# Half of a seven-tap convolution split between ScalarE and VectorE, and moved behind the output combine

### What is the reference?

```python
xn = layernorm(x)                                   # [8, 4096, 1024]
q, k, v = split(xn @ Wqkv)                          # 8 heads of 128
tele = softmax(q . k at lags 0,1,2,4,...,4096) . v
conv = causal depthwise convolution of v, 7 taps    # conv_w [1024, 7]
low  = (elu(q)+1) @ kv / z                          # kv, z summed over the sequence
attn = xn + (tele + conv + low) @ Wo
ffn  = sigmoid(xr @ W_r.T) * (relu(xk @ W_k.T)**2 @ W_v.T)
y    = x + attn + ffn
```

### What does the change do?

Chunks 4 to 7 of the convolution are emitted after all four pas. In them ScalarE computes the products of taps 1 to 6 into two alternating tiles of `s1_rg`, and VectorE adds them to its product of tap 0. The square roots of the next stage's layernorm move from behind q chunk 4 to behind q chunk 6, and the normalization from behind k chunk 1 to behind k chunk 3. The first two sigmoid writes into `s1_rg` wait for the convolution of the stage before.

```diff
--- before.py
+++ after.py
@@ -286,6 +286,38 @@
         W("vector", conv_fn, waits=wts, inc="dve")
         convh_done[st][ch] = pl.val["dve"]
 
+    def emit_conv_head_act(st, ch, ft_pe):
+        ujd = {}
+        addd = {}
+
+        def t0_fn(e, st=st, ch=ch):
+            return e.tensor_scalar(s1_cv[:, ch, :], s1_vh[:, ch, 0:512],
+                                   s_cw[:, ch, 0:1], None, ALU.mult)
+        W("vector", t0_fn,
+          waits=[("act", qkv_evac[(st, 16 + ch)]), ("d_cv", 16 * st),
+                 ("dve", carry_ci[st])], inc="dve")
+        addd[0] = pl.val["dve"]
+        for j in range(1, 7):
+            wts = [("dve", addd[j - 2] if j >= 2 else 0), ("pe", ft_pe)]
+            if j <= 2 and ch > 4:
+                wts.append(("dve", convh_done[st][ch - 1]))
+            W("scalar", (lambda st, ch, j: lambda e: e.activation(
+                s1_rg[:, j % 2, :], s1_vh[:, ch, j:512 + j], AF.Identity,
+                scale=s_cw[:, ch, j:j + 1]))(st, ch, j), waits=wts, inc="act")
+            ujd[j] = pl.val["act"]
+
+            def add_fn(e, st=st, ch=ch, j=j):
+                if j < 6:
+                    return e.tensor_tensor(s1_cv[:, ch, :], s1_cv[:, ch, :],
+                                           s1_rg[:, j % 2, :], ALU.add)
+                cinc(e.tensor_tensor(s1_cv[:, ch, :], s1_cv[:, ch, :],
+                                     s1_rg[:, j % 2, :], ALU.add))
+                cwt(e)
+                return e.tensor_copy(carry_v[:, ch, :], s1_vh[:, ch, 512:518])
+            W("vector", add_fn, waits=[("act", ujd[j]), ("dve", addd[j - 1])], inc="dve")
+            addd[j] = pl.val["dve"]
+        convh_done[st][ch] = pl.val["dve"]
+
     def emit_ln_a(st):
         pp = st % 2
         vars_ = [0] * 4
@@ -457,7 +489,7 @@
               waits=[("pe", mm_done)] + extra, inc="act")
             qkv_evac[(st, m)] = pl.val["act"]
 
-            if m == 4 and st + 1 < NST and st + 1 < nst_lim:
+            if m == 6 and st + 1 < NST and st + 1 < nst_lim:
                 nstds = emit_ln_sqrt(st + 1, nvars)
             if m == 7:
                 W("gpsimd", (lambda st: lambda e: e.dma_start(out=q_sp[st], in_=s1_qk[:]))(st),
@@ -488,7 +520,7 @@
                     wts.append(("dve", fkadd[ch - 2]))
                 W("vector", fka_fn, waits=wts, inc="dve")
                 fkadd[ch] = pl.val["dve"]
-                if m == 9 and st + 1 < NST and st + 1 < nst_lim:
+                if m == 11 and st + 1 < NST and st + 1 < nst_lim:
                     emit_ln_norm(st + 1, nstds)
             if m == 15:
                 W("gpsimd", (lambda st: lambda e: e.dma_start(out=k_sp[st], in_=s1_qk[:]))(st),
@@ -519,6 +551,8 @@
             W("tensor", rmm_fn, waits=wts, inc="pe")
             rmm = pl.val["pe"]
             sg_w = [("pe", rmm)]
+            if m < 2 and st > 0:
+                sg_w.append(("dve", convh_done[st - 1][7]))
             if m >= 4:
                 sg_w.append(("dve", fk_scr_done[st]))
             W("scalar", (lambda m, bsel: lambda e: e.activation(
@@ -703,8 +737,8 @@
             W("gpsimd", (lambda st, rt, g=g: lambda e: e.dma_start(
                 out=p_sp[st, :, rt, :], in_=s1_p[:, rt % 2, :]))(st, rt),
                 waits=[("dve", pas_arr[rt]), ("d_p", 16 * g)], inc="d_p", amt=16)
-
-            emit_conv_head(st, 4 + rt)
+        for ch in (4, 5, 6, 7):
+            emit_conv_head_act(st, ch, pl.val["pe"])
         pas_last[st] = pas_arr[3]
         p_spilled[st] = pl.val["d_p"]
         W("gpsimd", (lambda st: lambda e: e.dma_start(out=cv_sp[st], in_=s1_cv[:]))(st),
```

### Where does the old version spend its time?

How to read it: one execution, slowest core, us unless ns; L and a number is a source line. 1 busy time by engine, 2 the same in 40 slices (tenths; PEclk the granted TensorE clock), 3 DMA queues, 4 the chain that set the end, 5 groups by cost and what they waited for, 6 DMA issues and landing times.

```text
span 2449.5 us, 32693 instructions; the slowest of 8 cores (2430.1 to 2449.5 us)
## 1 busy us (share of the span) xinstructions
PE 1463.6 (60%) x10400; PEld 818.7 (33%) x10400; DVE 1436.4 (59%) x2064; ACT 686.9 (28%) x960; POOL 117.8 (5%) x137
## 2 busy tenths in 40 slices
PE   0087766787667766777694436364564837365574
PEld 0033323333233332433332214143341716153261
DVE  0265664856648556486575675838384655737375
ACT  0033232232322323223141314132241514133241
POOL 0001001010010100101010000000000000000000
PEclk9998877887788877888896668677786968677696
DMA  8610411303113031030212604030312204030300
GB/s 146 108 52 26 129 44 37 110 26 113 60 35 112 26 104 69 17 130 26 78 61 86 147 0 130 9 121 18 112 27 80 59 0 137 2 121 18 112 19 35
DMA packets 75230, 168.08 MB, mean 69 GB/s; under 512 B 38080, under 2 KB 38208, under 8 KB 69952
## 3 DMA queue, kind: packets, MB, share of 16 engines
q1 hardware_dynamic: 59632, 100.98, 13.2%
q0 software_dynamic: 15440, 65.02, 9.8%
HBM read 113.55 MB, written 67.11 MB: 74 GB/s over the span
## 4 chain that ended last, share of the span: by engine, by line
PE 39%; DVE 28%; DMA 14%; issue 10%; ACT 7%; DVEq 1%; SPq 1%; POOL 0%; ACTq 0%; POOLq 0%
DVE s_zb L986 9%; PE PS L433 5%; PE PS L513 5%; PE PS L570 5%; PE PS L541 5%; PE PS L862 3%; DMA s_vr<-vt_sp 3%; DVE s_cv L280 3%; DMA s_p<-p_sp 2%; PE PS L1019 2%; PE PS L866 2%; PE PS L911 2%; PE PS L1022 2%; PE PS L600 2%; PE PS L914 2%
## 5 line engine op out<-in xcount | busy, mean ns | idle before, releaser
L433 PE MATMUL PS<-s_xnfm,s_wq 128*128 128x512 bf16 x1536 | 388.0, 416 | 89.2 <-ACT s_qk L456 85.3
L280 DVE SCALAR_TENSOR_TENSOR s_cv<-s_vh,s_cw,s_cv 128x512 bf16<-128x512 bf16 x384 | 322.0, 839 | 44.6 <-DVE s_cv L280 3.2
L882 DVE RECIPROCAL s_rr<-PS 128x512 f32<-128x512 f32 x64 | 214.9, 3358 | 125.3 <-PE PS L866 125.1
L929 ACT ACTIVATE s_er<-PS,s_con 128x768 bf16<-128x768 f32 (+5 forms) x256 | 226.3, 887 | 162.2 <-PE PS L914 162.0
L433 PEld LDWEIGHTS PS<-s_xnfm,s_wq 128*128 128x128 bf16 x1536 | 159.0, 105 | 314.3 <-issue 165.9
L911 PE MATMUL PS<-s_q,s_kr 128*128 128x128 bf16 x1288 | 187.1, 231 | 97.3 <-DMA s_q<-q_sp 82.2
L986 DVE RECIPROCAL s_zb<-s_zb 128x1024 f32<-128x1024 f32 x32 | 209.6, 6551 | 36.7 <-ACT s_zb L981 36.7
L914 PE MATMUL PS<-s_id,s_mlog 128*128 128x128 bf16 x1288 | 188.0, 232 | 0.0
L911 PEld LDWEIGHTS PS<-s_q,s_kr 128*128 128x128 bf16 x1288 | 133.4, 104 | 103.8 <-issue 101.5
L862 PE MATMUL PS<-s_er,s_vr 128*128 128x128 bf16 x1288 | 119.3, 226 | 79.6 <-ACT s_er L929 48.0
L992 PE MATMUL PS<-s_fq,s_kvb 128*128 128x512 bf16 x32 | 18.5, 579 | 246.0 <-DVE s_h L1003 214.8
(11 more groups left out here) (101 smaller groups left out, 1853.8 us busy)
## 6 DMA issues: line engine op xcount, KB each, us to landing
s_xa<-x SPq DMA_DIRECT2D x32, 512.0 KB, 4.4
s_xb<-x SPq DMA_DIRECT2D x32, 512.0 KB, 3.9
p_sp<-s_p POOLq DMA_DIRECT2D x32, 512.0 KB, 4.5
s_p<-p_sp SPq DMA_DIRECT2D x32, 512.0 KB, 8.7
y<-s_p SPq DMA_DIRECT2D x32, 512.0 KB, 3.5
q_sp<-s_qk POOLq DMA_DIRECT2D x8, 1024.0 KB, 4.2
k_sp<-s_qk POOLq DMA_DIRECT2D x8, 1024.0 KB, 4.2
vt_sp<-s_vt POOLq DMA_DIRECT2D x8, 1024.0 KB, 8.1
```

What stands on the lines that cost most here:

```text
L280: cinc(e.scalar_tensor_tensor(s1_cv[:, ch, :], src, s_cw[:, ch, j:j + 1], s1_cv[:, ch, :], ALU.mult, ALU.add))
L433: last = e.matmul(bank(bsel, 0, 512), s1_wq[:, kc, 128 * m:128 * (m + 1)], s1_xnfm[:, kc, 1:513], start=(kc == 0), stop=(kc == 7), skip_gr ...
L882: cinc(e.reciprocal(s2_rr[:, 512 * half:512 * half + 512], PS[:, 512 * (6 + half): 512 * (6 + half) + 512]))
L929: return e.activation(s2_er[:, eslot, 0:128 * n], src, AF.Exp, bias=s_con[:, 0:1], scale=s_con[:, 1:2])
```

### How long did it take before?

| what | value |
|---|---|
| time of two runs | 2471.36 and 2540.23 us, median 2505.8 |
| time of the profiled execution | 2451.17 us |
| its span | 2449.5 us |
| busy over the span, PE / DVE / ACT / POOL | 60% / 59% / 28% / 5% |
| in 600 to 750 us (about one stage), PE / DVE / ACT | 105.10 / 93.64 / 43.54 us |
| granted clock in that stretch | 0.83 of full speed |
| share of the chain that ended last, PE / DVE / ACT | 39% / 28% / 7% |
| L280 (convolution, six of seven taps), all 384 | 322.0 us busy |

### What happened to the run time?

The kernel now needs 3.3% more time.

The changed kernel is slower. Its median over all runs is 2539.78 us, that of the kernel before 2492.19 us; the ratio of the comparable runs is 1.0327, with a 95% interval of 1.0287 to 1.0366. (In some executions one die ran at a lower granted clock; they are in the medians, not in the ratios.) The profiled execution took 2532.7 us, its span is 2531.2 us against 2449.5 us, 81.7 us more.

What follows compares the result with a forecast made beforehand. VectorE was taken to set the pace at the end of a first-sweep stage; 15 plus 18.8 is 34 us against 31.9, some 12 to 16 us more over the sweep. Forecast 2475 us, between 2445 and 2512.

Steps and rivals of the forecast that it cites:

- the sum: At a first-sweep stage's end: 15 us to the fourth pas's end plus 18.8 is 34, about 2 more than 31.9.
- The chunks no longer fill VectorE between the pas: At a stage's end, the third and fourth pas wait for stores of about 5.1 us each, giving back 6.5 us.
- Some 4.7 us: Per convolution chunk with six ScalarE products: some 4.7 us instead of 5.9; four chunks save about 5 us.
- They weren't what the chain waited for: Next stage's qkv matmuls stop after four groups, start at 731 instead of 737 us, and do not hold the chain.
- The moved square roots and normalization change no length of the chain: Next stage's layernorm square roots and normalization, emitted later, leave the chain's length unchanged.
- The strongest case against the forecast: Held-up qkv matmuls and q store arrive after VectorE: 6 us more per stage, about 2525 us; 15% for over 2% slower.

### Why was the prediction wrong?

The main cause of the 3.3% is VectorE waiting for transfers between the four combines at a stage's end (the pas, whose results go to DRAM through two tiles). In the kernel before, a convolution chunk (128 channels) of 5.8 us stood between them and covered each store; moved behind them, it covers nothing. In the changed kernel VectorE sat idle before the pas for 77.7 us in all, 16 times, until a store had landed; in the kernel before it never waited for one there. With the placement changed alone the kernel took 2521.41 us, 2.6% more than before. With four result tiles and four early loaded x tiles added to the whole change, so that no pas waited for a transfer, it took 2458.36 us, a ratio of 1.0000.

The forecast was 2475 us, within 2%, with an upper end of 2512; the measured median is 2539.78. The forecast added up some 2 us more per stage, 12 to 16 us over the first sweep; the profiled execution is 81.7 us longer. The step that failed is the size of this sum: in a middle stage the next stage's layernorm statistics began 7.5 us later than before (39.4 against 31.9 us after the first pas) where the sum had 2. The waits before the pas weigh most in it: 18.2 us for four pas of 8.2 in all, so 10.0 us were given back where the sum had 6.5.

- "The chunks no longer fill VectorE between the pas": the mechanism was right, and it is the main cause. Its size was off. The sum took 5.1 us for each store, a row of the old arrangement. In the new one the first store took 7.31 us and the second 5.49, with four x loads issued within 3.6 us around the first (before, one of them ran beside it), and 0.5 to 0.7 us more passed before each of the two was issued. The fourth pas ended after 18.2 us instead of 15. That is 3.2 us per stage. That the loads lengthened the store is read from the traces; no run changed them alone.
- "Some 4.7 us" for a chunk with products on ScalarE was too short: it took 5.24. A ScalarE pass was priced at 0.63 us, from an exponential over the same shape; the products took 0.72, six of them 4.27 instead of 3.8 us. Between two chunks ScalarE stood for 0.97 us, as no product of the next chunk may start before the last add; the sum had 0.8 for that. Over four chunks that is two more us per stage. With the waits the statistics began 39.4 us after the first pas, where the sum had 34.
- "They weren't what the chain waited for", of the next stage's qkv matmuls, is the step that failed in kind. It was read from the kernel before. In the changed one ScalarE copies v out of PSUM only behind its 24 products, and TensorE has four groups of qkv matmuls done by then instead of eleven. The chain of a middle stage now goes over these matmuls (21.58 us) and the q store (4.15 us), and VectorE waits 1.21 us for the first k copy. From the start of the statistics to the features of k that stage needs 29.9 us instead of 28.8, the other middle stages 30.5 to 32.5 instead of 28.3 to 28.8; with the chunks moved but all on VectorE it is 28.6 to 29.3. So the products ahead of the v copies cost 1 to 4 us per stage there; the sum had nothing for it.
- The sum counted all stages alike. The last first-sweep stage has no statistics of a next one, so VectorE has some 15 us less to do and TensorE's delay lies open: that stage grew by 16.5 us, nearly twice the growth of the others. With the products on ScalarE but the chunks left between the pas it grew by 10.0 us, while VectorE waited 16.24 us for the first k copy (2.48 before), and a middle stage shrank by 1.9; the two cancelled to a ratio of 1.0005.
- "The moved square roots and normalization change no length of the chain" was right: with these moves alone the ratio was 0.9991.
- The strongest case against the forecast was named as 6 us more in each stage by the held qkv matmuls and the q store behind them, 2525 us. The loss is of about that size, but its main part came from the store waits.

By differences of ratios: the chunks behind the pas cost 2.6%; the products on ScalarE cost nothing with the chunks between the pas (1.0005), and 0.7% with the chunks behind them, with the transfer waits (1.0327 against 1.0261) as without (1.0000 against 0.9933); the moves cost nothing. The 0.7% has wide error: both pairs of intervals overlap. Of its 16 us, the last first-sweep stage, 143.6 against 132.3 us, accounts for 11.

### What carries over to other kernels?

Work that stands between two instructions of a double buffered store is part of the buffering. Before it is moved, count how long the ring alone needs per tile: with two tiles and stores of 5 to 7 us, four combines of 2 us take 18 us, not 8. If it must move, give it more tiles first, for the stores and for the loads, since freeing one uncovers the other (here the ratio went from 1.0327 to 1.0171 with store tiles alone, and to 1.0000 with both). And when work goes to an engine of low busy share (ScalarE was 28% busy), look at what stands behind it in that engine's order, and at the one stage where nothing hides it.

### What did the runs show of the hardware?

The instruction views of the two ScalarE lines, the exponential before and the product after (durations in ns min/median/max, first and last start us, forms):

```profile
L477 ACT ACTIVATE s_fk<-s_rg x64: 629/629/631, 170.2 to 1257.3; 128x512 bf16<-128x512 bf16 x64
```

```profile
L304 ACT ACTIVATE s_rg<-s_vh,s_cw x192: 704/721/722, 268.7 to 1434.8; 128x512 bf16<-128x512 bf16 x192
```

- An ACTIVATE of 128x512 bf16 with a per-partition scale took 721 ns (median of 192), the exponential of the same shape without one 629 ns (median of 64); the two differ in function too. The Trainium skill, "ScalarE: Activation LUTs", section "What ACT_TABLE_LOAD costs", gives about 93 ns for each such pointer operand; the 92 ns between the two rows agree.
- The same 512 KB store took 5.13 us on the chain with its x loads spread out, and 7.31 us with four of them issued within 3.6 us. Around the same combine, the x loads for the third and fourth pas took a median of 6.6 us to land instead of 4.0. Where the x loads had been issued before the first pas (the placement with four tiles each), the four stores of a stage took a median of 2.9 us.
- TensorE's granted clock hardly moved: a mean of 0.787 on that core after, 0.796 before, and TensorE was busy for less time, 1440.4 against 1463.6 us for as many matmuls (10400). The loss can't be put down to it.
